# P times V ahead of the transposes in layer 0 of two attention blocks, exponentials ahead of the copies, and four places in the buffer of P

## The diff under test

TensorE does P times V directly behind the scores, ahead of both transposes of the slot. The order in which the bank of `ops` is handed out follows. `pr` gets four places in place of two, and the exponential of unit u waits for the transposes of unit u-4 in place of u-2. In slots that have a P times V, ScalarE does both exponentials first, then the move of the sums, now of the same slot's P times V, and then the copy of unit 2d. In the other slots ScalarE's order stays.

```diff
     for d in range(SLOTS):
+        if pv_of(d) is not None and pv_of(d)[1][0] == 0:
+            use["pv", pv_of(d)[0]] = 0, count[0]
+            count[0] += 1
         for f in BETWEEN[d] + behind(b, d):
             if f.lo == 0:
                 use[f.kind, f.p, f.h, f.c] = f.bank, count[f.bank]
                 count[f.bank] += 1
-        if pv_of(d) is not None and pv_of(d)[1][0] == 0:
-            use["pv", pv_of(d)[0]] = 0, count[0]
-            count[0] += 1
...
+PR = 4
...
-        pr = sb("pr", [P, 2, N])
+        pr = sb("pr", [P, PR, N])
...
-                                                   pr[:, i % 2, (4 * h + j) * P:(4 * h + j + 1) * P], idn[:])
+                                                   pr[:, i % PR, (4 * h + j) * P:(4 * h + j + 1) * P], idn[:])
...
+                    if pv_of(d) is not None:
+                        pv0(b, *pv_of(d))
                     transposes(b * T_BATCH + 2 * d, att(b, 2 * d), 2 * d)
                     for f in BETWEEN[d]:
                         fill(b, f)
                     transposes(b * T_BATCH + 2 * d + 1, att(b, 2 * d + 1), 2 * d + 1)
                     for f in behind(b, d):
                         fill(b, f)
-                    if pv_of(d) is not None:
-                        pv0(b, *pv_of(d))
...
-                nc.scalar.activation(pr[:, i % 2, :], sps[unit[0]][:], ACT.Exp, bias=nmax[:, i % 4:i % 4 + 1],
+                nc.scalar.activation(pr[:, i % PR, :], sps[unit[0]][:], ACT.Exp, bias=nmax[:, i % 4:i % 4 + 1],
...
-                    if d > 0 and pv_of(d - 1) is not None and pv_of(d - 1)[1][-1] == MT - 1:
-                        move(b, pv_of(d - 1)[0])
-                    p_out(tn + 2 * d, 2 * d)
+                    if pv_of(d) is None:
+                        p_out(tn + 2 * d, 2 * d)
                     for u in (2 * d + 2, 2 * d + 3):
                         if u < UNITS:
-                            exp(u, m + u, att(b, u), tn + u - 1, place(u))
+                            exp(u, m + u, att(b, u), tn + u - PR + 1 if u >= PR else None, place(u))
+                    if pv_of(d) is not None:
+                        if pv_of(d)[1][-1] == MT - 1:
+                            move(b, pv_of(d)[0])
+                        p_out(tn + 2 * d, 2 * d)
...
-                        exp(i + 2, m + i + 2, s_unit(b, first + i + 2), tn + i + 1, (i + 2) % GRP)
+                        exp(i + 2, m + i + 2, s_unit(b, first + i + 2), tn + i + 3 - PR if i + 2 >= PR else None, (i + 2) % GRP)
```

## What the kernel has to compute

```python
x_norm = group_norm(x, gamma, beta)
qkv = jnp.einsum('bchw,oc->bohw', x_norm, w_qkv) + b_qkv[None, :, None, None]
q, k, v = jnp.split(qkv, 3, axis=1)          # each to (B, 8 heads, 64, 1024)
attn = jnp.einsum('bhcn,bhcm->bhnm', q, k) * hd ** (-0.5)
attn = jax.nn.softmax(attn, axis=-1)
out = jnp.einsum('bhnm,bhcm->bhcn', attn, v)
proj = jnp.einsum('bchw,oc->bohw', out, w_proj) + b_proj[None, :, None, None]
return x + proj
```

## Baseline

| | |
|---|---|
| time, median of 3 runs | 3283.11 us (3282.95 to 3284.37) |
| the profiled execution | 3284.87 us, span 3282.6 us |
| TensorE matmul (PE) busy | 3240.5 us, 99% |
| TensorE weight load (PEld) busy | 2520.5 us, 77% |
| VectorE (DVE) busy | 1888.6 us, 58% |
| ScalarE (ACT) busy | 1344.4 us, 41% |
| GpSimd (POOL) busy | 586.8 us, 18% |
| chain that ended last | PE 93%, issue 3%, DVE 2%, ACT 1%, DMA 1% |
| PE idle before the transposes (L728), waiting for copies | 13.9 us in all, 8.2 of it for ScalarE's copy into `p_even` |
| exponential (L962) | 576 times, 1118 ns each |
| copy of half a unit by ScalarE (L970) | 595 ns each |
| row maxima (L1224) | 1220 ns each |
| move of the sums (L986) | 0.36 to 0.39 us each |

### Its profile

How to read it: one execution, slowest core, us unless ns; L and a number is a source line. 1 busy time by engine, 2 the same in 40 slices (tenths; PEclk the granted TensorE clock), 3 DMA queues, 4 the chain that set the end, 5 groups by cost and what they waited for, 6 DMA issues and landing times.

```text
span 3282.6 us, 49098 instructions
## 1 busy us (share of the span) xinstructions
PE 3240.5 (99%) x20050; PEld 2520.5 (77%) x20050; DVE 1888.6 (58%) x2745; ACT 1344.4 (41%) x2279; POOL 586.8 (18%) x651
## 2 busy tenths in 40 slices
PE   8999999999999999999999999999999999999989
PEld 5777887778877788777887778777787778877768
DVE  4666456673566635666356653667536764466643
ACT  3554225542355423553245532456224552245521
POOL 0223002230032300232003310124101240012300
PEclk9999999999999999999999999999999999999999
DMA  8322122220222302223022120221212212121111
GB/s 297 95 63 101 39 77 72 72 99 28 97 52 68 123 10 94 68 59 113 13 90 72 59 110 17 91 68 61 107 38 82 65 53 106 46 78 40 27 52 33
DMA packets 90069, 240.62 MB, mean 73 GB/s; under 512 B 29044, under 2 KB 39540, under 8 KB 79736
## 3 DMA queue, kind: packets, MB, share of 16 engines
q1 hardware_dynamic: 89848, 237.48, 22.4%
HBM read 205.68 MB, written 29.66 MB: 72 GB/s over the span
## 4 chain that ended last, share of the span: by engine, by line
PE 93%; issue 3%; DVE 2%; ACT 1%; DMA 1%; SPq 0%; POOL 0%; POOLq 0%; DVEq 0%
PE ops L637 22%; PE tps L728 16%; PE sps L683 14%; PE ops L742 14%; PE sps L716 12%; PE sps L637 8%; PE tps L637 3%; PE sps L651 2%; PE sps L781 1%; DVE pt L1240 1%; DMA wv_place<-wv_split 1%; ACT p_even L970 0%; ACT pr L962 0%; DMA w_raw<-in_wq 0%; DVE osum L1448 0%
## 5 line engine op out<-in xcount | busy, mean ns | idle before, releaser
L1224 DVE TENSOR_REDUCE nmax<-sps 128x1 f32<-128x1024 f32 x512 | 603.1, 1220 | 385.3 <-PE sps L716 375.8
L962 ACT ACTIVATE pr<-sps,nmax 128x1024 f32<-128x1024 f32 x576 | 639.0, 1118 | 337.8 <-DVE nmax L1434 298.5
L728 PEld LDWEIGHTS tps<-idn,pr 128*128 128x128 f32 x4608 | 515.2, 141 | 153.6 <-issue 114.5
L728 PE MATMUL tps<-idn,pr 128*128 128x128 f32 x4608 | 613.1, 276 | 13.9 <-ACT p_even L970 8.2
L1506 POOL TENSOR_TENSOR ob<-osum,rb 64x256 fp32r<-64x256 f32 x240 | 205.1, 855 | 2309.8 <-ACT osum L986 2300.8
L716 PE MATMUL sps<-kq 64*128 64x512 f32 x3072 | 424.7, 408 | 1.2 <-ACT v L944 1.2
L716 PEld LDWEIGHTS sps<-kq 64*128 64x128 f32 x3072 | 270.0, 184 | 136.0 <-issue 91.5
L637 PE MATMUL sps<-kq,xn 128*128 128x512 f32 x1536 | 363.0, 393 | 0.0
L637 PEld LDWEIGHTS sps<-kq,xn 128*128 128x128 f32 x1536 | 284.8, 188 | 57.5
L637 PE MATMUL ops<-xn,wqk 128*128 128x512 f32 x1152 | 296.2, 401 | 0.0
L637 PE MATMUL ops<-pt,v 128*128 128x256 f32 (+1 forms) x1536 | 271.4, 337 | 0.0
(11 more groups left out here) (141 smaller groups left out, 3573.4 us busy)
## 6 DMA issues: line engine op xcount, KB each, us to landing
rb<-inverse_sums SPq DMA_DIRECT2D x144, 256.0 KB, 3.7
pt<-m_split SPq DMA_DIRECT2D x16, 2048.0 KB, 7.9
wqk<-wqk_split SPq DMA_DIRECT2D x31, 1024.0 KB, 5.0
y<-in_x SPq DMA_DIRECT2D x8, 2048.0 KB, 7.9
out_x<-y SPq DMA_DIRECT2D x64, 256.0 KB, 2.1
wp<-wp_split SPq DMA_DIRECT2D x30, 512.0 KB, 4.6
trow<-in_x SPq DMA_DIRECT2D x28, 512.0 KB, 4.0
xa<-in_x SPq DMA_DIRECT2D x7, 2048.0 KB, 7.8
```

The lines of the kernel that those rows point to most:

```text
L728: last = nc.tensor.transpose(tps[h][:, j * P:(j + 1) * P], pr[:, i % 2, (4 * h + j) * P:(4 * h + j + 1) * P], idn[:])
L962: nc.scalar.activation(pr[:, i % 2, :], sps[unit[0]][:], ACT.Exp, bias=nmax[:, i % 4:i % 4 + 1], accum_out=rsum[:, i // GRP % 2, col:col + ...
L1224: op.tensor_reduce(out=nmax[:, i % 4:i % 4 + 1], in_=src[:], axis=AX.X, op=ALU.max, negate=True).then_inc(maxed, 1)
```

## Timing with the edit

The edit cost 3.1% of the run time.

The changed kernel took 3386.01 us (median of 4 runs, 3383.39 to 3387.65) against 3283.03 us before (median of 4, 3282.76 to 3284.37): a ratio of 1.0311 with a 95% interval of 1.0299 to 1.0324, 103 us slower. The profiled executions have spans of 3384.5 and 3282.6 us, 101.9 us apart; the granted clock of TensorE is 0.993 of full speed over the span, 0.997 before.

What follows compares the result with a forecast made beforehand. TensorE was taken to bound the kernel (99% busy, 93% of the chain); 92 us lost in half slots and 2 us in whole ones, less a few microseconds for overlapping stalls, gave 3370 us, range 3325 to 3395.

Steps and rivals of the forecast that it cites:

- TensorE bounds the kernel, and there is next to nothing to win: Whole kernel: TensorE busy 99% of the span, waits for copies of P about 14 us; at most a few microseconds removable.
- In half slots the second transposes wait for a copy that stands behind both exponentials; 92 us: Slots 22 to 29: 1.05 us lost, 1.4 in odd slots, about 2.3 and 1.8 in 26 and 27; 11.5 per batch.
- ScalarE's move of the finished sums, which stands ahead of the copy, adds 0.4 us in odd slots: Odd half slots: the 0.4 us move of the sums comes in between, so 1.4 us is lost instead of 1.05.
- Whole slots lose almost nothing, 2 us in all: Slots with whole P times V: second transposes wanted at about 6.8 us, copies done at 6.4 and 7.0; 2 us lost.
- The fourfold buffer buys nothing: Four places of `pr`: no gain claimed, since the exponentials wait for row maxima and not for places.
- The way to the other side: TensorE's changes between matmul kinds 0.1 us cheaper in 19 slots per batch, ScalarE's lateness hidden: 3268 us; faster given 0.03.

## Looking back

### Why the prediction held, and where a term missed

The forecast was slower, 3370 us with a range of 3325 to 3395, from 87 us of loss; the kernel took 3386.01 us against 3283.03, 103 us more. The main mechanism was forecast; that the total came within 16 us is in part luck, as a term that was too large and a term that was left out partly cancelled each other.

The main cause, stated outright: with P times V ahead of the transposes, the transposes of a slot start 1.9 us later in the slots that do half a P times V (22 to 29 of 32 in each batch), and ScalarE, which must do two exponentials and a copy before TensorE can go on, loses the time in which it used to copy. With the new order in these eight slots of a batch alone the kernel lost 81 of the 103 us; with the new order everywhere but in them it lost 25.

Point by point:

- *TensorE bounds the kernel, and there is next to nothing to win.* Right. TensorE's waits for ScalarE's copies of P were 10.9 us, and with the new order in whole slots alone they are 10.9 us still.
- *In half slots the second transposes wait for a copy that stands behind both exponentials; 92 us.* The mechanism was right and the size too large: the trace has 82.8 us, and some 8 us of these are the clock's (next point), so that the late copies make about 75 where 92 were forecast. An even slot lost 0.85 us where 1.05 was forecast, an odd one 1.12 for 1.4, slot 26 2.26 for 2.3 and slot 27 1.28 for 1.8 (these two have no other work between their transposes), without the clock. The forecast let the transposes' second half wait for the second half of ScalarE's copy, and then end 0.5 us behind it; by the trace the second unit's transposes, once started at 5.9 us into an even slot, run through without a second wait. In the eighth batch, which prepares no next norm, slot 26 lost only 1.0 us.
- *The clock.* The forecast had no term for it. Behind a wait of 2.63 us in slot 26 the granted clock was 0.50 in a window of 2.8 us, and twelve matmuls took 2.93 us for 1.65; some 8 us over seven batches, which hid a part of the oversizing above.
- *ScalarE's move of the finished sums, which stands ahead of the copy, adds 0.4 us in odd slots (0.35 in the sum).* It adds 0.27: with the move behind the copy odd slots take 6.91 us like the even ones.
- *Whole slots lose almost nothing, 2 us in all.* Right, 0.6 us up to slot 21. P times V takes 3.6 us there, and by its end both exponentials are nearly done, so the copy isn't late.
- *The step that failed: the sum stopped at the slots and had no term for what follows the last whole P times V of a batch.* That stretch lost 18.4 us between batches and 0.9 in the last. The transposes of unit 62 lost the P times V that used to stand between them and those of unit 61, and wait 0.60 us for VectorE's copy, 4.8 us in all. And the load of the next weights, which the queue issues behind a reciprocal, is issued 8.1 us before its use in place of 8.8 and takes 9.1 to 10.5 us in place of 7.8 to 9.0: 11.6 us of waits in 7 batches, the larger part of it from the longer transfer. With the load put ahead of that reciprocal's transfer the kernel took 3373.89 us, 12 us less; there it is issued 12.2 us before its use and takes 7.8.
- *The fourfold buffer buys nothing.* With it, and the old order, slots 22 to 29 took 385.2 us in all against 385.3. It neither helps nor harms there. The reason given, that the exponentials wait for row maxima and not for places, holds in the new order only with the four places: in slot 25 the first exponential starts at 1093.66, before the transposes that would have to empty its place of two have begun (1094.19). With two places it would have had to wait for them; that wasn't tried.
- *The way to the other side: a lower price for TensorE's changes between kinds of matmul.* It isn't there. The scores' start to the start of what follows is 1.59 us before transposes (1063.47 to 1065.06 before) and 1.58 us before P times V (1090.73 to 1092.31 after), and most pairs of slots with and without a whole P times V sum to 14.7 us in both kernels. The Trainium skill, page "TensorEngine Tiling (Array Packing)", section "Key Properties", says that a change of tiling mode drains the engine; the new order has as many such changes as the old one, and these numbers show no difference between them.

ScalarE's order alone is not the fault. With the copy first, as before the change, but P times V still in front, the kernel took 3412.53 us, and the next scores waited 95.6 us for exponentials. With the copy between the two exponentials it took 3345.93 us, the best that was tried with this place of P times V in all slots, and still 62 us slower than before. The Trainium skill, page "TensorE: Matmul & The Clock Gate", section "Architectural detail: the array is 16× 32×32, not 1× 128×128", calls the queues of ScalarE and VectorE strictly first in, first out; the three orders agree, as each time it is for the piece placed last that TensorE waits longest in all: the copy (74.1 us), or the second exponential (25.5 and 95.6 us).

What stays open: why the load took 9.9 us from issue to landing in the changed kernel and 8.1 before. In all five kernels in which the last whole P times V of a batch has its new place and the load stands behind the inverse sums it took 9.6 to 10.2 us, in the three others 7.8 to 8.1 (medians of 7). Open too is why the lower clock follows the same wait in six batches and not in the seventh (slots 26 and 27 took 15.34 us together in that one and up to 17.49 in the six).

### What to carry to other kernels

When an engine does several short pieces in a fixed order, ask for each piece what it now overlaps: moving TensorE's long piece between scores and transposes did not lengthen ScalarE's pieces, but it emptied the time in which ScalarE used to copy and put the copy behind 2.3 us of exponentials. Size such a change slot by slot, since the same order cost nothing where the inserted piece was 3.6 us long and 0.85 to 2.3 us where it was 1.9. And follow it to the end of the loop: what stood in front of the last slot's transposes was also slack for a copy and for a load.

### What the runs showed of the hardware that was not expected

Waits of 2.6 us on TensorE were followed by a stretch at half the full clock in six of seven batches: 0.50 over 1106.30 to 1109.10, and 0.50 to 0.55 between 2348 and 2354 us, where eight transposes took 1.94 us in place of 1.06. With the copy between the exponentials, where the longest wait is 1.8 us, only one batch of eight has slots that are longer by the same measure (7.96 and 8.05 us in place of 6.48). A wait as long as 2.6 us is not needed for it: with the copy ahead of both exponentials, where every half slot waits about 1.5 us, the granted clock was 0.51 over 695.00 to 698.50, right behind a wait of 1.61 us, and the twelve matmuls of the scores took 2.93 us there. One 2 MB load of the same bytes took 7.8 to 10.2 us (medians of 7) from issue to landing, in kernels that differ in their order and in the four places of `pr`.
